# Three changes at the start of an eight-core network kernel: when weight loads are issued, how wide the first weight matrix comes, and how many idle products stand ahead of the first real ones

## The chip, the cores and the metric

The kernel runs on the 8 NeuronCores of one Trainium2 chip, cores 0 to 3 on one die and 4 to 7 on the other. Each core works alone on one image of the batch; the weights are the same for all. The metric is the device time in microseconds of the slowest core, and lower is better.

## The reference

The input is x of shape 8 x 128 x 16 x 16, so each core has 128 channels by 256 positions. Six blocks follow each other:

```python
x = L0_conv(x)              # position attention: b = Wb x, c = Wc x (16 rows each), d = Wd x
                            # softmax(b^T c) d, times gamma, plus x
x = x + L1_conv(group_norm(x))      # 8-head attention with projections
t = tokens(x)
t = t + L2_attn(layer_norm(t))      # attention without weights
t = t + L2_ffn(layer_norm(t))       # 8 experts of 512, top-2 gates
t = t + L3_attn(layer_norm(t))      # 8 heads, rotary positions, window of 32
t = t + L3_ffn(layer_norm(t))       # shared expert and 8 routed ones, top 2
```

Only the first block matters here: Wb and Wc are 16 x 128, Wd is 128 x 128.

## The kernel before

Everything of one core fits into its on-chip memory, so each weight is loaded once and nothing is tiled over HBM. Each engine has its instructions written out by hand, in order, and engines meet only at semaphores.

SyncE (SP) issues the weight loads in a fixed order at the start, one behind the other on its queue: wbc (Wb, 16 zero columns, Wc, 80 zero columns), wd, l1w, then, after a wait for two memsets of GpSimd (`s_table`), bqkv, l2w, l3w, W1, W2, exw and Sdown. Its last act is the store of the output. ScalarE issues the load of the input xs (line 806) and loads its function table.

TensorE starts with idle products: `drive(place, b)` (line 381) multiplies a bf16 tile of zeros, drive_in, 128 x 128 by 128 x 256, into a bank that nobody reads. How many stand at each place is in the table `DRIVE`. Ten stand at `l0_start`. Then TensorE waits for wbc and xs and makes the first products (line 388: all 128 columns of wbc by xs, so that b lands in rows 0 to 15 and c in rows 32 to 47). Two more idle products stand at `l0_bc`; then it waits for the copies of b and c into bc_s, which ScalarE (line 815) and VectorE (line 981) make from the bank, and makes the scores (line 412), then d (line 391). Exponentials, transposes (lines 396, 401) and the output of the block (line 405) follow.

The bias products of the next block need bqkv (TensorE waits for it in front of line 431), the moments of the group norm come next, and VectorE's line 1015 writes XN_C0, the normalised input of the second block, which TensorE projects with l1w (line 448). ScalarE rounds W1 in `split_early` (line 831), in its queue ahead of the exponentials of the second block's attention.

Of the kernel before, what the change touches and what calls it, by code (L numbers as in the profile page):

```python
# [25 lines left out]
P = 128  # L26
# [10 lines left out]
FT = EXPERTS * FF // P  # L37
EH = 64
WIN = 32
KEYS = WIN + P  # L40
NO_KEY = -1.0e30
MAX_GROUPS = ((0, 1, 2), (3, 4, 5), (6, 7))
# [8 lines left out]
RSQRT_P, RSQRT_Q, RSQRT_R, RSQRT_S = 3.07464311, 2.76640812, 0.65471816, 0.89713888  # L51

DRIVE = {
# [27 lines left out]
def build(nc, A, out):  # L81
    with ExitStack() as ctx:
        def sb(name, shape, dt=F32):
            return ctx.enter_context(nc.sbuf_tensor(name, shape, dt))

        def sem(name):
            return ctx.enter_context(nc.semaphore(name))
# [6 lines left out]
        centring = sb("centring", [P, P])  # L94
        band, bandb, bandTb = sb("band", [P, 2, KEYS]), sb("bandb", [P, 2, KEYS], BF16), sb("bandTb", [P, 2, KEYS], BF16)
        picks = {n: sb(f"pick_of_{n}", [P, n, P], F32R) for n in sorted({len(g) for g in MAX_GROUPS})}
# [8 lines left out]
        wbc = sb("wbc", [P, P])  # L105
# [15 lines left out]
        def of_experts(w):  # L121
# [70 lines left out]
        s_x, s_wb, s_wd, s_bqkv, s_l1w, s_l2w, s_W1, s_W2, s_l3w, s_exw, s_out = (sem("in_" + n) for n in (  # L192
            "x", "wbc", "wd", "qkv_bias", "l1", "l2", "W1", "W2", "l3", "experts", "stored"))
        s_drive, s_table = sem("drive_ready"), sem("first_zeros")
# [62 lines left out]
        with nc.Block() as block:  # L257
            @block.sync
            def _(sp):
                sp.dma_start(wbc[:, :], A["wbc"]).then_inc(s_wb, 16)  # L260
                sp.dma_start(wd[:, :], A["wd"]).then_inc(s_wd, 16)
                sp.dma_start(l1w[:, :], A["l1w"]).then_inc(s_l1w, 16)
                sp.wait_ge(s_table, 2)
                sp.dma_start(bqkv[0:1, :], A["bqkv"]).then_inc(s_bqkv, 16)
                sp.dma_start(l2w[:, :], A["l2w"]).then_inc(s_l2w, 16)
                sp.dma_start(l3w[:, :], A["l3w"]).then_inc(s_l3w, 16)
                sp.dma_start(W1[:, :, :], A["W1"]).then_inc(s_W1, 16)
                sp.dma_start(W2[:, :, :], A["W2"]).then_inc(s_W2, 16)
                sp.dma_start(exw[:, :], A["exw"]).then_inc(s_exw, 16)
                sp.dma_start(Sdown[:, :], A["Sdown"]).then_inc(s_exw, 16)  # L270
                sp.wait_ge(s_ov, 1)
                sp.dma_start(out, out_s[:, :]).then_inc(s_out, 16)
                sp.wait_ge(s_out, 16)

            @block.gpsimd
            def _(pool):
                link = Chain(pool, link_p)
                nc.gpsimd.memset(table_in[:, :], 0.0).then_inc(s_table, 1)
                nc.gpsimd.memset(bqkv[:, :], 0.0).then_inc(s_table, 1)
                link(nc.gpsimd.memset(ones[:, :], 1.0))  # L280
                nc.gpsimd.affine_select(out=ident[:, :], in_=ones[:, :], compare_op=ALU.is_equal, fill=0.0,
# [17 lines left out]
                for rows in shift:  # L299
# [9 lines left out]
                link(nc.gpsimd.affine_select(out=band[:, :, :], in_=band[:, :, :], compare_op=ALU.is_ge, fill=NO_KEY,  # L309
                                             base=WIN, pattern=[[0, 2], [-1, KEYS]], channel_multiplier=1))  # L310
                link(nc.gpsimd.affine_select(out=band[:, :, :], in_=band[:, :, :], compare_op=ALU.is_gt, fill=NO_KEY,
                                             base=0, pattern=[[0, 2], [1, KEYS]], channel_multiplier=-1))
                link(nc.gpsimd.memset(band[:, 0, 0:WIN], NO_KEY))
                link(nc.gpsimd.tensor_copy(bandb[:, :, :], band[:, :, :]))
                link(nc.gpsimd.memset(band[:, :, :], 0.0))
                for t in range(NT):
                    link(nc.gpsimd.affine_select(out=band[:, t, :], in_=band[:, t, :], compare_op=ALU.is_ge, fill=NO_KEY,
                                                 base=-WIN * t, pattern=[[1, KEYS]], channel_multiplier=-1))
                    link(nc.gpsimd.affine_select(out=band[:, t, :], in_=band[:, t, :], compare_op=ALU.is_gt, fill=NO_KEY,
                                                 base=WIN * (t + 1), pattern=[[-1, KEYS]], channel_multiplier=1))  # L320
                nc.gpsimd.tensor_copy(bandTb[:, :, :], band[:, :, :]).then_inc(s_consts, 1)
# [55 lines left out]
            def _(pe):  # L377
                def drive(place, b):

                    for _ in range(DRIVE[place]):  # L380
                        nc.tensor.matmul(bank[b][:, 0:N], drive_in[:, 0:P], drive_in[:, :], start=True, stop=True)  # L381


                pe.wait_ge(s_drive, 1)
                drive("l0_start", 7)
                pe.wait_ge(s_wb, 16)
                pe.wait_ge(s_x, 16)
                nc.tensor.matmul(bank[0][:, 0:N], wbc[:, :], xs[:, :], start=True, stop=True).then_inc(s_bc, 1)
# [64 lines left out]
                def attention(L, windowed, W, residual):  # L453

                    def scores(u):
# [5 lines left out]
                        if windowed:  # L461
                            nc.tensor.matmul(to[:, 0:2 * KEYS], identb[:, :], bandb[:, :, :].rearrange("p t s -> p (t s)"),
                                             start=True, stop=False, skip_group_check=True)
                            nc.tensor.matmul(to[:, WIN:KEYS], q[:, T(0)], k[:, T(0)], start=False, stop=False, skip_group_check=True)
                            nc.tensor.matmul(to[:, KEYS:2 * KEYS], q[:, T(1)], k[:, P - WIN:N], start=False, stop=True,  # L465
# [842 lines left out]
```

## Time and profile before

| | us |
|---|---|
| median of three runs | 110.83 (110.17 to 110.94) |
| the profiled execution, slowest core | 111.46 |
| its span on core 3, from the first to the last instruction | 109.7 |
| spans of the other seven cores | 107.4 to 109.4 |
| TensorE busy on core 3 | 99.1 (90% of the span) |

The time of an execution is that of its slowest core and holds some time around the span. The profile has one execution, with a trace of every core. All times in it count from the start of the core's span. A timeline row gives start, duration, engine and line, operation, what is written from what, how many instructions were merged, and in brackets how long the engine was idle before and what ended that.

### The profile page before, as it was taken

How to read it: one execution, taken by the hardware profiler on the slowest of the kernel's cores; microseconds unless marked ns; L12 is line 12 of the kernel's file. 1: busy time of each engine (PE TensorE's matmuls, PEld its weight loads, DVE VectorE, ACT ScalarE, POOL GpSimd, SP SyncE). 2: the span in 40 equal slices, each digit the busy share in tenths (PEclk: the TensorE clock that was granted, in tenths of full speed). 3: DMA queues.
4: the chain of work that ended last, by engine and by line, in shares of the span. 5: the costliest groups of instructions: out<-in, count | busy, mean ns of one | idle time of the engine just before them, and what ended most of it. 6: DMA issues, size and time to landing. Idle time of an engine off the chain costs nothing.

```text
span 109.7 us, 2070 instructions; the slowest of 8 cores (107.4 to 109.7 us)
## 1 busy us (share of the span) xinstructions
PE 99.1 (90%) x726; PEld 83.3 (76%) x726; DVE 77.7 (71%) x227; ACT 59.9 (55%) x134; POOL 39.1 (36%) x77
## 2 busy tenths in 40 slices
PE   5799988699998899999999999899669999999990
PEld 4368877578856677889999999598559996779760
DVE  5355777699548879799999994269887725476731
ACT  5034005957963533659999999456475652315600
POOL 7910008766740000049997777017000082000000
PEclk9999999999999999999999999999999999999998
DMA  2599989870000000000000000000000000000001
GB/s 68 98 286 239 281 328 233 337 292 15 3 0 6 0 0 0 0 3 0 6 0 0 0 0 0 0 6 3 0 0 0 0 6 0 0 0 0 6 0 48
DMA packets 1532, 6.21 MB, mean 57 GB/s; under 512 B 305, under 2 KB 882, under 8 KB 1266
## 3 DMA queue, kind: packets, MB, share of 16 engines
q1 hardware_dynamic: 1378, 5.95, 18.7%
q8 instruction: 6, 0.10, 0.4%
q10 hardware_dynamic: 144, 0.13, 0.3%
q14 instruction: 4, 0.03, 0.1%
HBM read 5.95 MB, written 0.13 MB: 55 GB/s over the span
## 4 chain that ended last, share of the span: by engine, by line
PE 65%; DVE 20%; ACT 4%; issue 3%; DMA 3%; POOL 1%; DVEq 0%; ACTq 0%
PE bank L684 13%; PE bank L677 4%; PE bank L381 4%; DVE negmax L1044 3%; PE bank L525 3%; DMA xs<-in_x 3%; PE bank L498 3%; PE bank L545 3%; PE bank L751 3%; PE bank L490 2%; PE bank L679 2%; PE bank L793 2%; PE bank L412 2%; PE bank L601 1%; DVE Kp L1039 1%
## 5 line engine op out<-in xcount | busy, mean ns | idle before, releaser
L356 POOL TENSOR_TENSOR h_s<-ET 128x256 f32<-128x256 f32 x25 | 17.6, 734 | 19.0 <-ACT ET L933 18.4
L381 PE MATMUL bank<-drive_in 128*128 128x256 bf16 x150 | 22.3, 286 | 1.1 <-DVE drive_in L971 1.1
L1178 DVE TENSOR_TENSOR z_s<-bank,PB 128x1024 f32<-128x1024 f32 (+1 forms) x17 | 18.9, 1154 | 0.0
L381 PEld LDWEIGHTS bank<-drive_in 128*128 128x128 bf16 x150 | 15.2, 103 | 3.7 <-DVE drive_in L971 1.1
L933 ACT ACTIVATE ET<-z_s,l2w 128x512 f32<-128x512 f32 x26 | 16.7, 709 | 1.6 <-DVE z_s L1178 1.6
L684 PE MATMUL bank<-h_s,W 128*128 128x256 f32 x64 | 17.2, 380 | 0.2 <-POOL h_s L356 0.2
L677 PE MATMUL bank<-XN_C,W_hi 128*128 128x256 f32 x32 | 12.6, 395 | 0.0
L684 PEld LDWEIGHTS bank<-h_s,W 128*128 128x128 f32 x64 | 10.6, 189 | 0.9 <-issue 0.3
L1044 DVE TENSOR_REDUCE negmax<-bank 128x2 f32<-128x512 f32 (+1 forms) x16 | 8.6, 584 | 2.1 <-PE bank L465 1.4
L677 PE MATMUL bank<-XN_C,W_lo 128*128 128x256 f32 x32 | 9.0, 281 | 0.0
L679 PE MATMUL bank<-XN_lo,W_hi 128*128 128x256 f32 x32 | 8.9, 282 | 0.0
L867 ACT ACTIVATE ET<-bank 128x512 f32<-128x512 f32 (+1 forms) x16 | 7.4, 515 | 2.5 <-PE bank L498 2.3
L374 POOL TENSOR_TENSOR ex_lo<-exw,ex_hi 128x512 fp32r<-128x512 f32 (+1 forms) x3 | 2.9, 1010 | 12.2 <-DVE shift_T L1050 12.2
L677 PEld LDWEIGHTS bank<-XN_C,W_lo 128*128 128x128 f32 x32 | 6.1, 190 | 0.5
L677 PEld LDWEIGHTS bank<-XN_C,W_hi 128*128 128x128 f32 x32 | 6.1, 189 | 0.5
L679 PEld LDWEIGHTS bank<-XN_lo,W_hi 128*128 128x128 f32 x32 | 6.0, 189 | 0.0
L490 PE MATMUL bank<-Qs,Kp 128*128 128x256 f32 (+2 forms) x32 | 5.7, 295 | 0.0
L498 PE MATMUL bank<-shift,pick_of 128*128 128x256 f32 (+2 forms) x32 | 5.2, 286 | 0.0
L545 PE MATMUL bank<-ident,qk_T 128*128 128x128 f32 x32 | 3.9, 274 | 1.3 <-DVE qk_T L1033 1.3
L331 POOL TENSOR_TENSOR W_lo<-W,W_hi 128x512 fp32r<-128x512 f32 x3 | 3.8, 1276 | 3.1 <-DVE shift_T L1050 1.9
L490 PEld LDWEIGHTS bank<-Qs,Kp 128*128 128x128 f32 x32 | 4.8, 193 | 0.0
L545 PEld LDWEIGHTS bank<-ident,qk_T 128*128 128x128 f32 x32 | 3.5, 141 | 1.7 <-ACT qk_T L846 1.7
(279 smaller groups left out, 216.2 us busy)
## 6 DMA issues: line engine op xcount, KB each, us to landing
W<-in_W SPq DMA_DIRECT2D x2, 2048.0 KB, 16.5
exw<-in_exw SPq DMA_DIRECT2D x1, 836.0 KB, 20.1
l3w<-in_l3w SPq DMA_DIRECT2D x1, 304.0 KB, 5.5
l1w<-in_l1w SPq DMA_DIRECT2D x1, 256.5 KB, 5.7
xs<-in_x ACTq DMA_DIRECT2D x1, 128.0 KB, 3.3
out<-XN_T SPq DMA_DIRECT2D x1, 128.0 KB, 1.7
wd<-in_wd SPq DMA_DIRECT2D x1, 64.5 KB, 3.2
wbc<-in_wbc SPq DMA_DIRECT2D x1, 64.0 KB, 3.1
```

What stands on the lines that cost most here:

```text
L356: nc.gpsimd.tensor_tensor(h_s[:, f % H_RING, :], g_s[:, f % G_RING, 0, :], g_s[:, f % G_RING, 1, :], ALU.add).then_inc(s_hp, 1)
L381: nc.tensor.matmul(bank[b][:, 0:N], drive_in[:, 0:P], drive_in[:, :], start=True, stop=True)
L490: nc.tensor.matmul(to[:, cols], Kp[:, u, T(kt)], Qs[:, u // HPB, queries], start=(not windowed and kt == 0), stop=False, skip_group_check= ...
L498: ins = nc.tensor.matmul(to[:, cols], picks[n][:, i, :], shift[g][:, queries], start=False, stop=(kt == NT - 1), skip_group_check=True)
L545: ins = nc.tensor.transpose(bank[3 + 2 * t + kind][:, T(b)], qk_T[:, t, kind, HPB * b:HPB * (b + 1), :, :].rearrange("p h r d -> p (h r d) ...
L677: nc.tensor.matmul(to, w[:, f, :], XN_C[1][:, :], start=(half == 0 and i == 0), stop=False, skip_group_check=True)
L679: nc.tensor.matmul(to, W1_hi[:, f, :], XN_lo[1][:, :], start=False, stop=(half == 1), skip_group_check=True).then_inc(s_U, 1)
L684: nc.tensor.matmul(bank[7][:, 0:N], W2[:, f, :], h_s[:, f % H_RING, :], start=(f == 0), stop=(f == FT - 1)).then_inc(s_D, 1)
L867: nc.scalar.activation(ET[:, u, 0:width], bank[T_BANKS[u]][:, 0:width], ACT.Exp, scale=HD ** -0.5).then_inc(s_E[L], 1)
L933: nc.scalar.activation(g, z, ACT.Gelu, bias=b1[:, f:f + 1]).then_inc(s_g, 1)
L1044: nc.vector.tensor_reduce(negmax[:, :, u], bank[u % S_RING][:, 0:width].rearrange("p (t k) -> p t k", t=NT), AX.X, ALU.max, negate=True).t ...
L1178: nc.vector.tensor_tensor(z_s[:, pair % Z_RING, tiles, :, :], up[:, tiles, :, :].broadcast_to(shape), PB[:, None, :, :].broadcast_to(shape ...
```

## The change

- The loads of l1w and of all that stands behind it on SP's queue wait until xs has landed.
- wbc is stored and loaded as 48 columns (Wb, 16 zero columns, Wc); the other 80 columns on chip are set to zero by a memset on GpSimd, for which TensorE waits ahead of the first products. SP's wait for GpSimd's memsets counts three instead of two.
- There are eleven idle products instead of ten ahead of the first products, and three instead of two ahead of the scores.

```diff
+BC_COLS = 48
...
-    "l0_start": 10, "l0_bc": 2, "l0_max": 2, "l0_turn": 2, "l0_stats": 3, "l0_norm": 18,
+    "l0_start": 11, "l0_bc": 3, "l0_max": 2, "l0_turn": 2, "l0_stats": 3, "l0_norm": 18,
...
-                sp.dma_start(wbc[:, :], A["wbc"]).then_inc(s_wb, 16)
+                sp.dma_start(wbc[:, 0:BC_COLS], A["wbc"]).then_inc(s_wb, 16)
                 sp.dma_start(wd[:, :], A["wd"]).then_inc(s_wd, 16)
+                sp.wait_ge(s_x, 16)
                 sp.dma_start(l1w[:, :], A["l1w"]).then_inc(s_l1w, 16)
-                sp.wait_ge(s_table, 2)
+                sp.wait_ge(s_table, 3)
                 sp.dma_start(bqkv[0:1, :], A["bqkv"]).then_inc(s_bqkv, 16)
...
                 nc.gpsimd.memset(table_in[:, :], 0.0).then_inc(s_table, 1)
+                nc.gpsimd.memset(wbc[:, BC_COLS:P], 0.0).then_inc(s_table, 1)
                 nc.gpsimd.memset(bqkv[:, :], 0.0).then_inc(s_table, 1)
...
                 drive("l0_start", 7)
+                pe.wait_ge(s_table, 2)
                 pe.wait_ge(s_wb, 16)
                 pe.wait_ge(s_x, 16)
...
-        "wbc": np.concatenate([I["L0_conv_Wb"].T, np.zeros((P, 16), np.float32), I["L0_conv_Wc"].T, np.zeros((P, 80), np.float32)], axis=1),
+        "wbc": np.concatenate([I["L0_conv_Wb"].T, np.zeros((P, 16), np.float32), I["L0_conv_Wc"].T], axis=1),
```

## Rows read from the trace of the kernel before

**Rows 1.** Cores: span and mean granted clock of TensorE, four of the eight

```profile
core 0: 107.4 us, clock 0.997
core 1: 108.2 us, clock 1.000
...
core 3: 109.7 us, clock 0.995
...
core 6: 109.4 us, clock 0.999
```

**Rows 2.** Timeline of core 3: start, duration, engine and line, idle before

```profile
0.83 0.42 POOL L279 MEMSET bqkv<- 128x384 f32 x1
...
1.12 2.32 PE L381 MATMUL bank<-drive_in 128*128 128x256 bf16 x10 [1.12 <-DVE drive_in L971]
...
3.14 0.91 DVE L978 MEMSET Kp<- 64x1024 f32 x1 [0.27 <-issue]
...
4.25 1.19 PE L388 MATMUL bank<-xs,wbc 128*128 128x256 f32 x2 [0.81 <-DMA xs<-in_x]
...
15.75 0.41 DVE L1015 TENSOR_SCALAR XN_C<-R_C,gm,rstd 128x256 f32<-128x256 f32 x1
...
21.02 2.18 ACT L831 CAST W_hi<-W 128x512 fp32r<-128x512 f32 x4
```

**Rows 3.** Timeline of core 0

```profile
3.41 1.17 PE L388 MATMUL bank<-xs,wbc 128*128 128x256 f32 x2
...
5.17 1.10 PE L412 MATMUL bank<-bc_s 128*128 128x256 f32 x4 [0.38 <-DVE bc_s L981]
...
13.42 0.41 DVE L1015 TENSOR_SCALAR XN_C<-R_C,gm,rstd 128x256 f32<-128x256 f32 x1
```

**Rows 4.** Timeline of core 1

```profile
3.40 1.19 PE L388 MATMUL bank<-xs,wbc 128*128 128x256 f32 x2
4.38 0.64 PE L381 MATMUL bank<-drive_in 128*128 128x256 bf16 x2
5.19 2.00 PE L412 MATMUL bank<-bc_s 128*128 128x256 f32 x4 [0.17 <-DVE bc_s L981]
7.02 0.61 PE L391 MATMUL bank<-wd,xs 128*128 128x128 f32 x4
...
9.98 0.38 PE L431 MATMUL bank<-eps_row,ones 1*128 1x2 f32 x2
...
14.16 0.41 DVE L1015 TENSOR_SCALAR XN_C<-R_C,gm,rstd 128x256 f32<-128x256 f32 x1
```

**Rows 5.** Timeline of core 6

```profile
3.54 1.19 PE L388 MATMUL bank<-xs,wbc 128*128 128x256 f32 x2
...
7.17 1.06 PE L391 MATMUL bank<-wd,xs 128*128 128x128 f32 x4
...
15.36 0.41 DVE L1015 TENSOR_SCALAR XN_C<-R_C,gm,rstd 128x256 f32<-128x256 f32 x1
```

**Rows 6.** Timeline of core 3, SP's queue: issues of loads

```profile
1.70 0.42 SPq L262 DMA_DIRECT2D l1w<-in_l1w  x1
...
2.62 0.35 SPq L265 DMA_DIRECT2D l2w<-in_l2w  x1
...
3.48 0.43 SPq L267 DMA_DIRECT2D W<-in_W  x1
```

**Rows 7.** DMA issues of core 3: size, us from issue to landing

```profile
xs<-in_x ACTq DMA_DIRECT2D x1, 128.0 KB, 3.3
...
l2w<-in_l2w SPq DMA_DIRECT2D x1, 24.0 KB, 4.9
```

**Rows 8.** Tile W on core 3: W1 lands first (min), W2 last

```profile
DMA to landing us min/median/max: 13.4/16.5/19.7
```

**Rows 9.** DMA issues of core 0: size, us from issue to landing

```profile
xs<-in_x ACTq DMA_DIRECT2D x1, 128.0 KB, 2.5
...
wbc<-in_wbc SPq DMA_DIRECT2D x1, 64.0 KB, 2.2
```

## The prediction

> **What bounds the kernel now.** I read the spans of the cores first, because the time is that of the slowest. They run from 107.4 us (core 0) to 109.7 (core 3); core 6 has 109.4, and the other six lie between core 0 and core 1, which has 108.2 [rows 1]. All run one program on inputs of one shape, so the question is where 2.3 us arise. The timelines of cores 3, 0, 1 and 6 answer it: take the start of XN_C0 (line 1015, the first normalised input) and subtract it from the span. Core 3: 109.7 - 15.75 = 93.95; core 0: 107.4 - 13.42 = 93.98; core 1: 108.2 - 14.16 = 94.04; core 6: 109.4 - 15.36 = 94.04 [rows 1 to 5]. From there on all need the same 94.0. The whole spread comes out of the first 16 us, and only those are touched by the change, apart from its later loads.
>
> In that stretch two things differ. **First, the start of the first products** (line 388, Wb and Wc on the input): 3.41 on core 0, 3.40 on core 1, 3.54 on core 6, and 4.25 on core 3, where TensorE stood idle for 0.81 us until xs landed [rows 2 to 5]. The load of xs took 3.3 us there and 2.5 on core 0 [rows 7, 9].
>
> **Second, the level of TensorE's clock.** The mean granted clock of 0.995 to 1.000 [rows 1] hides it, so I read durations. Ten idle products take 2.32 us [rows 2] and two take 0.64 [rows 4]; eight more cost 1.68, so 0.21 us for 256 columns, which is the 1.2 GHz level. The scores (line 412, four products) take 1.10 us on core 0, but 2.00 on core 1: half speed [rows 3, 4]. The products of line 391 right behind take 0.61 on core 1, which has risen by then, and 1.06 on core 6, which has not [rows 4, 5]. From the first products to XN_C0 core 0 needs 13.42 - 3.41 = 10.01, core 1 10.76, core 3 11.50 and core 6 11.82. So a rise within the scores' end costs 0.75 against an early one, and a missed rise 1.5 to 1.8.
>
> What did TensorE do before those rises? Cores 0 and 1 had no gap ahead of the first products that the timeline prints; core 3 had 0.81, and core 6 began 0.13 late [rows 2 to 5]. One more hole lies ahead of the scores, where the copies of bc_s are awaited, 0.17 on core 1. The two that waited for data ahead of the first products are the two slowest cores.
>
> **The change part by part.**
>
> *One idle product more at the start.* The tenth ends its 256 columns at 1.12 + 10 x 0.21 = 3.22, the eleventh at 3.43. Core 0 starts the real products at 3.41, so TensorE had been waiting for xs (issued at 0.80, landed 2.5 later, 3.3) and the eleventh fills that hole [rows 2, 3, 9]. Bounds of its cost: 3.43 - 3.41 = 0.02, or the full step of 0.21. I take 0.1, since the first products followed the landing by about 0.1 on core 0 (3.41 after 3.3) and on core 3 (4.25 after 4.1). On a core as late as core 3 it costs nothing.
>
> *One idle product more ahead of the scores.* On core 1 the two start at 4.38 and the scores at 5.19. A third occupies 4.80 to 5.01; its modelled end, 4.38 + 0.64 + 0.21 = 5.23, is 0.04 past the scores' start. Cost between 0 and 0.04, I take 0; what hides it is the copy of bc_s on ScalarE and VectorE. What it gives is that the hole of 0.17 is nearly filled [rows 4].
>
> *l1w and all behind it on SP wait for xs.* With xs at 3.3, l1w is issued at about 3.45 instead of 1.70, 1.75 later, and everything queued behind it moves alike: bqkv, l2w, l3w, W1, W2, exw, Sdown [rows 6]; the output's store comes 100 us later and doesn't feel it. Who would notice?
> - bqkv: TensorE waits for it in front of line 431, at 9.98 on core 1 [rows 4]. Its landing isn't shown; l2w, issued behind it, lands at 2.62 + 4.9 = 7.52 [rows 6, 7]. Moved whole: 9.3, so 0.7 of cover. Without that cover each 0.1 us is 0.1 us of the end, because lines 431 to 436 run up to the group moments.
> - l1w is ahead of l2w in the queue, so 9.3 also bounds it roughly, against a reader behind XN_C0 (14.2). Hidden.
> - W1: ScalarE reads it at 21.02 on core 3, ahead of the exponentials of the first attention. It lands at 3.48 + 13.4 = 16.9; moved whole, 18.6 [rows 2, 6, 8]. On core 1 the reader comes 1.6 earlier (as XN_C0 does), 19.4. Cover 0.8.
>
> The cost is 0 at the likely end, and 0.1 to 1 us only if landings stretch past these covers. What it gives: during the landing of xs, wbc and wd nothing else of this core's loads is in flight. On core 3 xs fell behind while l1w, bqkv and l2w were queued; on core 0 it did not, with the same queue. So the trace allows the gain (0.8 us on a core as core 3) and doesn't prove it.
>
> *wbc as 48 columns.* It moves 24 KB instead of 64 and lands with or ahead of xs; before, on core 0, 2.2 against 2.5 [rows 9], so 0.3 of slack and nothing on the path. The nearest row in shape is l2w, which also has 48 columns in 128 rows; on core 3 it landed at 7.52 from the middle of the queue, so its own cost can't be separated [rows 6, 7]. The nearest row of a load at the head of its queue that fell behind is xs on core 3, by 3.3 - 2.5 = 0.8. So wbc lands between 3.0, or a little earlier for the fewer bytes, and 3.8; the late end would put 0.4 on the path. I take 0, by wbc's own row on core 0.
>
> *Memset of the other 80 columns on GpSimd, and two raised counts.* The memset of 384 columns takes 0.42 and starts at 0.83 [rows 2], so that of 80 takes some 0.1 and is done at 0.95. The waits for it, TensorE's in front of the first products at 3.43 and SP's in front of bqkv, find it done. It pushes the rest of GpSimd's queue back by 0.1: the identity, for which VectorE's constants wait, the last of them the memset of Kp that ends at 3.14 + 0.91 = 4.05. At 4.15 it is still ahead of the end of the first products, 4.59 on core 1 (3.40 + 1.19), which VectorE awaits next [rows 2, 4]. No cost; without that cover, 0.1.
>
> **The sum.** The profiled execution took 111.46 with a span of 109.7, so 1.76 lies around it. If no core waits for xs and none misses the rise, the slowest core is like core 1: 108.2 + 0.1 = 108.3, and 108.3 + 1.76 = 110.06, **110.1 us**, 1.4 below the profiled execution. Against the median of 110.83 it is 0.7 less, 0.7%: the median run, at the same 1.76, had a slowest core of 109.07, so it too held a core that missed the rise, but hardly one like core 3. The lowest run, 110.17, is what a run without one gives.
>
> **The rivals.**
>
> *All cores rise early.* If the fuller stream lifts the clock on each core before the scores, all look like core 0: 107.4 + 0.1 + 1.76 = 109.3; one or two a bit later give up to 109.7. For it: two idle products more. Against it: on core 1 TensorE streamed without a printed gap from 1.12 to 5.02 and was still at half speed through the scores, so a fuller stream alone doesn't set the moment.
>
> *The change doesn't do what it says.* One core in eight still waits for xs, or still misses the rise: then 109.4 + 0.1 + 1.76 = 111.3 as on core 6, or 110.8 as in the median run. For it: on core 0 the same queue did no harm, so what held xs on core 3 may be something else, and core 6 missed the rise with only 0.13 of delay. The Trainium skill, in "TensorE: Matmul & The Clock Gate", section "Part 1: The HAM clock gate", says that the low level is the default, that activity lifts it, and that the point of the rise shifts from run to run of one kernel; the rows agree, as one stream rose ahead of the scores on core 0 and after line 391 on core 6. By that rule no number of idle products fixes the moment, and this rival would keep its 110.8 to 111.3.
>
> *The short rows of wbc hold the first products.* This one is slower. Rows of 192 bytes replace rows of 512; if the load takes 2 us longer, 4.2 instead of 2.2, it lands at 5.0, the first products start at 5.1, and the gap costs the rise on most cores as on core 3: 5.1 + 11.5 + 94.0 + 1.76 = 112.4. It decides from a landing at 3.4 on, and comes to over 1% from about 4.5. For it: nothing of this shape is in the trace at the head of a queue. Against it: l2w, alike in shape, was in by 7.52 although l1w's far larger load stood ahead of it. The Trainium skill, "DMA: Bandwidth & Descriptors", section "Specifications", gives 512 bytes as the least transfer at line rate, with a read-modify-write below it; the change crosses that limit downwards. By that sentence this rival stands; no run here shows it yet.
>
> **How the numbers follow.** A measurement of this kernel tells about 1% from no change: its three runs lie 0.7% apart. One percent below the median is 109.72, one above 111.94. Forecast 0.60 (109.6 to 110.5; 0.08 of it under 109.72); early rise 0.17, all under; no effect 0.16, all within 1%; short rows, with late bqkv or W1 as its lesser kin, 0.07, over. So faster 0.25, same 0.68, slower 0.07. The range of 109.4 to 111.3 holds the forecast, the case without effect and most of the early rise, and leaves out the slow case.
>
> **What would show it.** In the changed profile the first products start at 3.45 to 3.55 on every core; no core waits for xs by more than 0.1; line 391 takes about 0.61 on all eight; spans lie within 107.4 to 108.4; l1w is issued near 3.45; line 431 doesn't wait for a DMA, nor does line 831. It is wrong if a core still starts its first products at 4 or later, if line 391 takes 1.06 on any, or if TensorE is released by a landing of wbc or bqkv.

## The result, and the profile after

| | before | after |
|---|---|---|
| median of all executions, us | 111.06 (8, 110.17 to 115.97) | 109.86 (8, 109.31 to 115.78) |
| ratio | | 0.9893, interval 0.9856 to 0.9930 |
| the profiled execution, us | 111.46 | 109.87 |
| its spans, us | 107.4 to 109.7 | 107.1 to 108.1 |

So the change is worth 1.1%, some 1.2 us. The ratio leaves out three of the eight executions after, that of 115.78, in which two cores ran at a mean granted clock of 0.90, and those of 111.50 and 111.58, in which one core, at 109.8 and 109.9, stands over 1 us behind all others. Experiment E4 shows what such a core is. They belong to the changed kernel: without the longest execution on either side the means are 110.93 before and 110.24 after, so with these two counted the gain is 0.7 us.

The cores first, as in [rows 1]: span and mean granted clock of the kernel after.

```profile
core 0: 108.1 us, clock 1.000
core 1: 107.1 us, clock 0.997
core 2: 108.1 us, clock 1.000
core 3: 108.1 us, clock 1.000
core 4: 107.2 us, clock 0.997
core 5: 108.0 us, clock 1.000
core 6: 107.8 us, clock 1.000
core 7: 108.0 us, clock 1.000
```

No core is at 109 any more. The timeline of core 3 (start, duration, engine and line, idle before), now the slowest; lines 388, 412, 391, 431, 831 and 1015 of before are 392, 416, 395, 435, 835 and 1019 here.

```profile
0.83 0.17 POOL L281 MEMSET wbc<- 128x80 f32 x1
...
1.12 2.53 PE L384 MATMUL bank<-drive_in 128*128 128x256 bf16 x11 [1.12 <-DVE drive_in L975]
...
3.14 0.33 SPq L264 DMA_DIRECT2D l1w<-in_l1w  x1
3.23 0.55 PEld L392 LDWEIGHTS bank<-xs,wbc 128*128 128x128 f32 x2
...
3.44 1.06 PE L392 MATMUL bank<-xs,wbc 128*128 128x256 f32 x2
...
3.97 0.35 SPq L267 DMA_DIRECT2D l2w<-in_l2w  x1
4.29 0.85 PE L384 MATMUL bank<-drive_in 128*128 128x256 bf16 x3
...
4.83 0.43 SPq L269 DMA_DIRECT2D W<-in_W  x1
5.10 2.05 PE L416 MATMUL bank<-bc_s 128*128 128x256 f32 x4
...
6.94 0.67 PE L395 MATMUL bank<-wd,xs 128*128 128x128 f32 x4
9.95 0.38 PE L435 MATMUL bank<-eps_row,ones 1*128 1x2 f32 x2
14.14 0.41 DVE L1019 TENSOR_SCALAR XN_C<-R_C,gm,rstd 128x256 f32<-128x256 f32 x1
19.40 2.18 ACT L835 CAST W_hi<-W 128x512 fp32r<-128x512 f32 x4
```

Against [rows 2]: the first products start at 3.44 instead of 4.25, with no bracket behind them, so TensorE waits for nothing; on the seven other cores they start at 3.44 or 3.45. The scores have no bracket either: the hole of [rows 4] is closed here (cores 1 and 4, which rose earlier, wait 0.27 there). They still run at half speed here (2.05), and the clock has risen by line 395 (0.67), which takes 0.61 to 0.67 on all eight cores; nowhere 1.06 as on core 6 before [rows 5]. From XN_C0 on 108.1 - 14.14 = 93.96 remain, as before (94.0 to 94.2 on the eight cores).

The loads of core 3, issue to landing, and tile W (W1 lands first, min), beside [rows 7, 8]:

```profile
l1w<-in_l1w SPq DMA_DIRECT2D x1, 256.5 KB, 3.5
xs<-in_x ACTq DMA_DIRECT2D x1, 128.0 KB, 2.3
...
wbc<-in_wbc SPq DMA_DIRECT2D x1, 24.0 KB, 2.1
l2w<-in_l2w SPq DMA_DIRECT2D x1, 24.0 KB, 2.9
```

```profile
DMA to landing us min/median/max: 12.3/15.4/18.4
```

xs took 2.2 to 2.3 us on all eight cores, so l1w could be issued at 3.03 to 3.17. And the loads that start later land hardly later, or earlier: l2w at 3.97 + 2.9 = 6.87 (7.52 before), W1 at 4.83 + 12.3 = 17.1 (16.9 before).

### The profile page after: what moved, and what is told of

It reads as the page before. It is cut to its first block, busy times and chain, and to the rows that moved or that the text cites. A ratio compares the mean times of both kernels' runs of the same rounds, so it can differ in the third digit from the quotient of the medians.

```text
span 108.1 us, 2075 instructions; the slowest of 8 cores (107.1 to 108.1 us)
## 1 busy us (share of the span) xinstructions
PE 98.4 (91%) x728; PEld 83.0 (77%) x728; DVE 77.5 (72%) x227; ACT 59.9 (55%) x134; POOL 39.2 (36%) x78
## 4 chain that ended last, share of the span: by engine, by line
PE 70%; DVE 20%; ACT 4%; issue 3%; DVEq 0%; ACTq 0%
PE bank L688 13%; PE bank L384 6%; PE bank L681 6%; DVE negmax L1048 3%; PE bank L529 3%; PE bank L683 3%; PE bank L502 3%; PE bank L549 3%; PE bank L755 3%; PE bank L494 2%; PE bank L797 2%; PE bank L416 2%; PE bank L605 1%; DVE Kp L1043 1%; DVE Qs L1041 1%
```

## The experiments

Every execution lists the span of each core, which makes the effect countable. The kernel before ran 29 times beside E1 to E4: 60 of its 232 core spans are over 108.7 us, in 27 of the 29 executions, and few lie close to that line. Counts below mean that line, and a core over it is called late. E5 to E8 ran on another chip, on which the kernel before took 113.38, so their times don't compare with the others and their ratios only with care. There every core needs 96.2 to 96.6 us behind XN_C0 instead of 94.0, so the line is drawn at 111.0: the kernel before has 61 of 272 spans over it, in 31 of 34 executions (without one of 117.64).

**E1, the wait alone.**

```diff
                 sp.dma_start(wd[:, :], A["wd"]).then_inc(s_wd, 16)
+                sp.wait_ge(s_x, 16)
                 sp.dma_start(l1w[:, :], A["l1w"]).then_inc(s_l1w, 16)
```

> The kernel before with the wait of l1w for xs alone (128 columns of wbc, ten and two idle products). Theory (the three parts add up: the wait brings xs in early on every core, the idle products close the holes): xs lands 2.3 to 2.5 us after its issue on all cores, the first products start at 3.25 to 3.45, the hole of 0.17 ahead of the scores stays, some core still misses the rise of the clock in about every second execution; time 110.2 to 111.0, ratio 0.993 to 1.0. Rival one (the wait is the whole gain): 109.9, ratio 0.989, no core over 108.4. Rival two (chance of the rise, no part does anything): ratio 1.0 with spans up to 109.8 on one core in most executions.

Measured: 110.68, ratio 0.9975 (0.9950 to 1.0001), so hardly anything; 10 of 96 spans over the line, in 9 of 12 executions. The theory expected a late core in about every second. xs lands in 2.3 to 2.5 and the first products start at 3.27 to 3.48. Rival one (the wait is the whole gain) falls.

**E2, the 48 columns alone** (with the memset and TensorE's wait for it).

```diff
-                sp.dma_start(wbc[:, :], A["wbc"]).then_inc(s_wb, 16)
+                sp.dma_start(wbc[:, 0:BC_COLS], A["wbc"]).then_inc(s_wb, 16)
```

> The kernel before with wbc as 48 columns and its memset alone. Theory: wbc lands by 2.0 to 2.2 us, xs as before in 2.5 with a late core now and then; ratio 0.997 to 1.003. Rival one: also 1.0. Rival three (the 40 KB fewer are what brings xs in early): xs lands in 2.3 on all cores, ratio 0.990 to 0.995.

Measured: 110.80, 0.9969 (0.9940 to 0.9998); 11 of 96, in 8 of 12 executions. xs lands in 2.3 on five cores and in 2.5 to 2.7 on three: between theory and rival three.

**E3, the idle products alone.**

```diff
-    "l0_start": 10, "l0_bc": 2,
+    "l0_start": 11, "l0_bc": 3,
```

> The kernel before with eleven and three idle products alone. Theory: first products at 3.44 on a core whose xs is in time, the third product fills the hole ahead of the scores, fewer cores miss the rise than before but one with a late xs still does; time 110.0 to 110.8, ratio 0.991 to 0.998. Rival one (the wait is the whole gain): ratio 1.0 to 1.002. Rival two (chance): 1.0.

Measured: 110.18, 0.9931 (0.9903 to 0.9959); 3 of 96 spans. As the theory had it, and over half of the whole gain. xs lands in 2.4 to 2.7, the first products start at 3.44 to 3.68, and on those that start late the scores follow 1.79 later, as before. Core 6, the slowest, rises in time and still has a span of 108.5:

```profile
3.62 1.19 PE L388 MATMUL bank<-xs,wbc 128*128 128x256 f32 x2
...
5.41 1.98 PE L412 MATMUL bank<-bc_s 128*128 128x256 f32 x4
7.22 0.61 PE L391 MATMUL bank<-wd,xs 128*128 128x128 f32 x4
```

**E4, the whole change again** (no edit).

> The changed kernel once more beside its parts, with nothing altered. Theory: 109.8, ratio 0.988 to 0.992; first products at 3.44 on all cores, spans 107.1 to 108.2 in most executions. Rival two (chance of the rise): the lead of its first eight runs was luck, ratio 0.995 to 1.0 here, with a core at 109.4 to 109.9 in most executions.

Measured: 109.84, 0.9892 (0.9875 to 0.9909); the lead was no luck. One of 40 spans is over the line, 109.8, and it fell into the profiled execution. The timeline of that core 5, and its landing of xs:

```profile
4.20 0.33 SPq L264 DMA_DIRECT2D l1w<-in_l1w  x1
4.32 1.19 PE L392 MATMUL bank<-xs,wbc 128*128 128x256 f32 x2 [0.67 <-DMA xs<-in_x]
...
6.11 2.05 PE L416 MATMUL bank<-bc_s 128*128 128x256 f32 x4
```

```profile
xs<-in_x ACTq DMA_DIRECT2D x1, 128.0 KB, 3.4
```

It looks like core 3 of before: xs comes 1.1 late, TensorE idles, line 395 takes 1.06 and XN_C0 starts at 15.82. But l1w, the load that was held back, was issued only at 4.20, when xs had landed. Nothing of this core behind wd was in flight, so xs can be late without the loads that wait. Whether the cause is that of before is open: there wbc was late too (3.1), here it took 2.0. The loads of the other cores are not excluded either.

**E5, the hole ahead of the scores opened.**

```diff
-    "l0_start": 11, "l0_bc": 3,
+    "l0_start": 11, "l0_bc": 0,
```

> The changed kernel with no idle product ahead of the scores instead of three, so the hole there grows from 0 to some 0.8 us. Theory (a core rises late when TensorE has a hole before it): many cores stay at half speed past line 395, spans of 108.8 to 109.9 on at least one core in nearly every execution, time 110.8 to 111.5. Rival (the earlier xs is the whole gain): as the changed kernel, 109.8, spans to 108.2.

Measured: ratio 1.0023 (0.9996 to 1.0049): the whole gain is gone though xs is as early (2.2 to 2.5) and the first products start at 3.44 to 3.48. 54 of 88 spans are over the line of this chip, in every execution (without one of 115.19). Five of eight cores of the profiled execution missed the rise. First two lines core 5, last two core 4:

```profile
5.10 2.05 PE L416 MATMUL bank<-bc_s 128*128 128x256 f32 x4 [0.60 <-DVE bc_s L985]
6.94 1.06 PE L395 MATMUL bank<-wd,xs 128*128 128x128 f32 x4
...
5.11 1.10 PE L416 MATMUL bank<-bc_s 128*128 128x256 f32 x4 [0.60 <-DVE bc_s L985]
6.04 0.61 PE L395 MATMUL bank<-wd,xs 128*128 128x128 f32 x4
```

The same hole of 0.60 stands before both, and both start their scores when core 3 does after the whole change (5.10), so the hole alone is new. Core 4 had risen by its scores and is not harmed; core 5 had not, and stayed at half speed past line 395. The spans are 111.6 and 109.7.

**E6, two idle products ahead of the scores.**

```diff
-    "l0_start": 11, "l0_bc": 3,
+    "l0_start": 11, "l0_bc": 2,
```

> The changed kernel with two idle products ahead of the scores instead of three, as before. Theory: the hole of some 0.1 to 0.2 is back, but nothing stands ahead of the first products, so few cores miss: 109.8 to 110.3, ratio to before 0.989 to 0.994. Rival (the third product is what counts): spans of 108.8 to 109.5 on a core in most executions, 110.6 to 111.0.

Measured: 0.9902 (0.9883 to 0.9921), as good as the whole change. The hole of 0.17 is back on seven cores, and none of the profiled execution missed the rise; 2 of 88 spans are over the line (111.9 each). The third product is not what counts.

**E7, ten idle products at the start.**

```diff
-    "l0_start": 11, "l0_bc": 3,
+    "l0_start": 10, "l0_bc": 3,
```

> The changed kernel with ten idle products at the start instead of eleven. xs lands at 3.0 to 3.1 there, so the first products can start at 3.23 instead of 3.44. Theory: the eleventh only fills time in which xs is late; without it the slowest core gains up to 0.2: 109.6 to 109.8. Rival (the eleventh is needed for the rise): cores at 108.8 to 109.5 come back, 110.3 to 111.0.

Measured: 0.9917 (0.9890 to 0.9944). The first products start at 3.23 to 3.46, as xs lands in 2.3 to 2.5. Four of twelve executions hold a late core (113.5 to 114.0; 4 of 96 spans), the others are at 112.0 to 112.3. Neither the gain nor the loss expected is shown.

**E8, the columns and the idle products, without the wait** (the line of E1 taken out of the changed kernel).

```diff
-                sp.wait_ge(s_x, 16)
```

> The changed kernel without the wait of l1w for xs: 48 columns and the idle products only. Theory (the wait brings xs in 0.1 to 0.3 earlier and hides the weight load of the first products): xs in 2.3 to 2.7, first products at 3.44 to 3.7, scores 1.75 to 1.8 after them, 110.0 to 110.2. Rival (the wait does nothing beside the others, as l1w's data flow only after 3 us anyway): 109.8, xs in 2.3.

Measured: 0.9925 (0.9900 to 0.9950). xs lands in 2.2 to 2.7; on seven cores the first products start at 3.44, on one at 3.67. 2 of 96 spans are over the line. This is nearer to the theory than to the rival: the wait would be worth some 0.3% beside the others, but the interval overlaps that of E4 (0.9875 to 0.9909), so it is not shown.

**E9, the wait and the columns, without the idle products.**

```diff
-    "l0_start": 11, "l0_bc": 3,
+    "l0_start": 10, "l0_bc": 2,
```

> The changed kernel with ten and two idle products as before: the wait and the 48 columns without the idle products. Theory (the idle products close the hole that makes cores miss the rise; the loads only bring xs in earlier): xs in 2.3, first products at 3.23 to 3.3, a hole of 0.17 ahead of the scores, and cores that miss the rise come back in over half of the executions: ratio 0.993 to 0.997. Rival (early data alone do it): ratio 0.989 to 0.991.

Measured: 109.76, 0.9874 (0.9841 to 0.9906), and 0 of 48 spans over the line. My theory expected misses here; the rival was right. Core 1, the slowest:

```profile
3.23 1.06 PE L392 MATMUL bank<-xs,wbc 128*128 128x256 f32 x2
4.08 0.63 PE L384 MATMUL bank<-drive_in 128*128 128x256 bf16 x2
4.89 1.99 PE L416 MATMUL bank<-bc_s 128*128 128x256 f32 x4 [0.17 <-DVE bc_s L985]
6.71 0.61 PE L395 MATMUL bank<-wd,xs 128*128 128x128 f32 x4
```

The hole of 0.17 is there and the rise still comes. What is gone is the hole ahead of the first products: they start at 3.23 to 3.25 on all cores, right where the tenth idle product ends.

**E10, the wait and the idle products, wbc with 128 columns** (and without the memset and the waits for it).

```diff
-                sp.dma_start(wbc[:, 0:BC_COLS], A["wbc"]).then_inc(s_wb, 16)
+                sp.dma_start(wbc[:, :], A["wbc"]).then_inc(s_wb, 16)
```

> The changed kernel with wbc as 128 columns again: the wait and the idle products. Theory (40 KB fewer bring xs in some 0.1 to 0.2 earlier, ahead of the end of the idle products): xs in 2.4 to 2.5, first products at 3.44 to 3.5, scores 1.7 to 1.8 after them, ratio 0.991 to 0.993. Rival (the columns are worth nothing): as the changed kernel, 0.989.

Measured: 109.89, 0.9890 (0.9860 to 0.9920), 0 of 48. xs lands in 2.3 to 2.5, as expected, but the time is that of the whole change, as the rival had it: no gain from the columns is seen once the other two are there.

**E11, wd behind the wait too.**

```diff
-                sp.dma_start(wd[:, :], A["wd"]).then_inc(s_wd, 16)
                 sp.wait_ge(s_x, 16)
+                sp.dma_start(wd[:, :], A["wd"]).then_inc(s_wd, 16)
```

> The changed kernel with wd behind the wait for xs too, so that only wbc and xs are in flight at first. If wd's packets are what now and then holds the last packets of xs (a core at its time plus 1.6 in about every fourth execution): no such execution in twelve, and ratio 0.987 to 0.990 with xs in 2.1 to 2.2. Rival (the late xs comes from elsewhere): two to four executions with such a core as in the changed kernel, ratio 0.989 to 0.991. If wd lands after line 395 wants it, the cores that rise early lose up to 0.6, and the slowest core loses little.

Measured: 109.87, 0.9889 (0.9857 to 0.9922), 0 of 48. No late xs in six executions, but E12 beside it had none in six either, so this settles nothing about its cause. No cost of wd's later issue is seen.

**E12, the whole change beside E9 to E11** (no edit).

> The changed kernel as it is, beside the three others on the same chip: ratio 0.988 to 0.991, xs in 2.2 to 2.3, first products at 3.44, one core late by some 1.6 in about every fourth execution.

Measured: 109.82, 0.9890 (0.9861 to 0.9919), 0 of 48; xs in 2.2 to 2.3 on six cores and 2.7 on two, which start at 3.64 and 3.67 and still rise in time.

**What they say together.** Each part alone lowers the count of late cores (60 of 232 before; 10, 11 and 3 of 96), and the idle products by far the most. The time is that of the slowest of eight cores, so one late core in 9 or 8 of 12 executions leaves the wait at 0.9975 and the columns at 0.9969. The idle products alone leave one in 3 of 12, no more than the whole change (3 in the 12 executions of the first result and E4, without that of 115.78); what they lack is early data, with first products at up to 3.68 and spans up to 108.6 without a late core: 0.9931. With any two of wait, columns and idle products the ratio is 0.9874 to 0.9925.

What makes a core late is, by these runs, idle time of TensorE ahead of the rise. E5 shows it for a hole of 0.60: 54 of 88 spans late, though xs and the first products are as early as after the whole change. For short holes the counts show it: some 0.2 ahead of the first products (xs at 2.5 under ten idle products) and 0.17 ahead of the scores go with a quarter of the cores late. With the first closed and the second left, 0 of 48 (E9) and 2 of 88 (E6) are late. With the second filled and up to 0.24 left of the first, 3 and 4 of 96 are late (E3, E7). No run fills the second with the first left whole. A short hole does not decide for a single core. Core 4 of the kernel before had the holes of core 6 [rows 5], began later still, and rose in time (span 107.8):

```profile
3.57 1.19 PE L388 MATMUL bank<-xs,wbc 128*128 128x256 f32 x2
...
5.36 1.13 PE L412 MATMUL bank<-bc_s 128*128 128x256 f32 x4 [0.17 <-DVE bc_s L981]
```

E9 would be the simplest form, wait and columns without a further idle product. Its interval overlaps that of the whole change, 0.9874 against 0.9890, so it is not shown to be faster.

## Why the prediction was right, and where it wasn't

- **What bounds the kernel**: right. The spread between cores arose before XN_C0 and has shrunk from 2.3 to 1.0 us, and 94.0 to 94.2 remain behind it. One reading fails: "The two that waited for data ahead of the first products are the two slowest cores" came from four cores, and core 4 (above) waited as long as core 6 and is not slow.
- **The time**: 110.1 forecast, 109.86 measured, inside the range of 109.4 to 111.3. The gain is 1.2 us against the 0.7 forecast. 0.23 of the difference is the median of the kernel before, 111.06 over eight executions instead of 110.83 over three; 0.2 is the slowest core, 108.1 instead of 108.3. At 1.1% it lies just past the line of 1%, to which side I had given 0.25, against 0.68 for no change; the interval holds both sides of that line. The forecast counts on no late core; that held in 9 of those 12 executions, and so the median agrees with it.
- **The term of +0.1 for the eleventh idle product**: as the only term at the start it was mis-sized, and the stretch came out with the other sign. The first products start 0.04 later than on core 1 before (3.44 against 3.40), but the scores come 0.09 earlier (5.10 against 5.19). The term left out what early data give. With wbc and xs in at 2.9 and 3.1, the weights of the first products are loaded under the last idle product: at 3.23 in the timeline after. Before, the load waited for data (the bracket names wbc, but that was in at 0.81 + 2.2 = 3.0; xs, at 3.3, came last):

```profile
3.37 0.50 PEld L388 LDWEIGHTS bank<-xs,wbc 128*128 128x128 f32 x2 [0.41 <-DMA wbc<-in_wbc]
```

  (core 1 of the kernel before). The stretch from the first products to the idle ones behind them shrank from 0.98 (4.38 - 3.40) to 0.85 (4.29 - 3.44). E9's core 1 has it with ten idle products too (4.08 - 3.23 = 0.85), and E3's core 6 has 0.98 with eleven (4.60 - 3.62), so it is the early data that do it. The eleventh itself is not free: without it, that core of E9 has its scores at 4.89, 0.21 earlier, the upper bound of the prediction.
- **The third idle product**: it costs nothing, as costed (scores at 5.10 with it, 5.10 to 5.11 without it in E6). That it is worth anything is not shown.
- **The wait**: its cost, 0, was right, and the bounds of the covers were too careful: l2w landed 0.65 earlier instead of up to 1.75 later, W1 0.2 later. What I hoped it would give failed as a step: it does not cure a late xs of 0.8 us. E4 has one, with the waiting loads not yet issued and first products at 4.32, which the prediction itself named as a sign of being wrong. So it is in part the rival "the change doesn't do what it says", at 111.5 to 111.6 in three of those 12 executions (only the one of E4 has a trace). What early data gave instead, xs in 2.2 to 2.3 rather than 2.5, is a term that the prediction did not have ("With xs at 3.3"). Wait and columns bring it together: xs takes 2.3 to 2.5 with the wait alone (E1) or without the columns (E10), and with the columns alone 2.3 on five cores, 2.5 to 2.7 on three (E2).
- **The 48 columns**: cost 0, right. The rival of the short rows falls: wbc landed in 1.9 to 2.1 instead of 2.2. The Trainium skill ("DMA: Bandwidth & Descriptors", "Specifications") has a read-modify-write below 512 bytes; no cost of it is seen at this size, as with the wait in both the 24 KB in rows of 192 bytes landed in 1.9 to 2.2 (E12) and the 64 KB in rows of 512 in 2.1 to 2.4 (E10).
- **The memset**: cost 0, right. It took 0.17 instead of some 0.1, was done at 1.00, and the memset of Kp behind it ended at 4.15, as forecast, ahead of VectorE's next copy at 4.54.
- **All cores rise early**: no. Six of the eight cores after still make their scores or part of them at half speed, and E9 to E12 spread from 107.0 to 108.2 in the same way. The Trainium skill's sentence that the point of the rise shifts from run to run ("TensorE: Matmul & The Clock Gate", "Part 1: The HAM clock gate") agrees with that: on one stream of instructions the scores took 1.10 on cores 1 and 4 and 2.05 on core 3. But the prediction went on that no number of idle products fixes the moment, so that its rival would keep 110.8 to 111.3; the idle products alone came to 110.18 and cut the late cores from 60 of 232 to 3 of 96 (E3).

## What to carry to other kernels

Where the time is that of the slowest of several cores, look first at where the spread between cores arises, and count late cores over executions rather than read one profile. Ahead of TensorE's rise to full speed, short idle holes count: with 0.2 us at one place and 0.17 at another a quarter of the cores lost 1 us or more, and closing the first was enough to bring that to 2 of 136. What brings the first operands in earlier pays twice, since the weight load then hides under the work in front (0.98 to 0.85 here).

## What the runs showed that I had not expected

- Loads held back by 1.4 us landed no later: on core 3 l1w was in at 3.14 + 3.5 = 6.64, though before, issued at 1.70, it took 5.7 and was in at 7.40. Over the eight cores it was in at 5.7 to 7.4 before and at 5.6 to 6.7 after.
- Now and then one core's xs takes 1.1 us longer than on the others (3.4 against 2.1 to 2.3 in E4), with few loads of its own beside it. It costs that core some 2 us and the kernel its gain in that execution. What holds it is open: not this core's loads behind wd (E4); wd itself (E11 had too few executions to tell) and the loads of the other cores are not excluded.
- The same kernel took 2.1% more on another chip (113.38), with a mean granted clock of about 0.974. The 2.4 us arise behind XN_C0: on core 1 of E6 the granted clock was 0.93 from 40 to 80 us and 1.00 in the rest.
